# Bias rows made on chip, a reordered first projection, a reordered last tile and unread products in early waits

### What does this kernel compute?

```python
# layer 0: mixture from the conditions, then a projection with routed LoRA (top 1 of 4)
att = softmax(mlp(cond))                       # 128 x 8
agg_w, agg_b = einsum('bk,koi->boi', att, weight), att @ bias_k
y = einsum('boi,bih->boh', agg_w, x) + agg_b[:, :, None]
x = x + y @ W_up.T + lora(y, argmax(y @ gate_w.T + expert_bias))
# layer 1: grouped convolution with context, then a projection with routed LoRA (top 2 of 8)
c = conv1d(x, weight, groups=4) + (cond @ c_weight.T + bias)[:, :, None]
x = x + c @ W_base.T + b_base + lora(c, top2(softmax(c @ W_gate.T)))
```

### What does the change do?

1. The first tile's 128 bias rows are the product of a matrix of ones with att times bias_k, copied from PSUM by ScalarE; the read of the rows from memory covers the others. The second half of W_base is loaded earlier.
2. up(0) runs all high-by-high products of both halves, then the high-by-low and low-by-high ones.
3. In the last tile the eight xq transfers go out on three queues; the two transposed halves of c have separate banks; the base product goes to other banks, gate columns first; the delta is done half by half; the output is stored in two halves on two queues.
4. TensorE runs products of the identity that nobody reads, ahead of its early waits.

```diff
+            dve.tensor_tensor(att_bias[:], attT[:, 0:SPT].unsqueeze(2).to_broadcast([KATT, SPT, C]),
+                              biask_s[:].unsqueeze(1).to_broadcast([KATT, SPT, C]), ALU.mult).then_inc(attbias_ready, 1)
...
+            pe.matmul(ps_turn[:, 0, 0:P], ones8[:], att_bias[:].rearrange("k b o -> k (b o)"), start=True, stop=True)\
+                .then_inc(row0_done, 1)
...
+            act.wait_ge(row0_done, 1)
+            act.activation(rows[:, 0:P], ps_turn[:, 0, 0:P], ACT.Copy).then_inc(row0_ready, 1)
...
             load_base(0)
+            load_base(1)
...
-            sp.dma_start(rows[:, 0:EARLY], rows_dram[0:EARLY].partition_broadcast(P)).then_inc(rows_in[0], 16)
-            load_base(1)
             load_x(1, 1)
+            sp.dma_start(rows[:, P:EARLY], rows_dram[P:EARLY].partition_broadcast(P)).then_inc(rows_in[0], 16)
...
-            dve.wait_ge(rows_in[0], 16)
             y_sum(0)
...
+            def keep_busy(into, count, width):
+                for _ in range(count):
+                    pe.matmul(into[:, 0:width], ident[:], ident[:, 0:width], start=True, stop=True)
+            spare = ps_base[:, 1]
+            keep_busy(spare, 3, P)
             pe.wait_ge(in_cond, 16)
             pe.transpose(ps_mix[:, 0, 0:P], cond_s[:], ident[:]).then_inc(cond_turned, 1)
+            keep_busy(spare, 2, P // 2)
...
+            keep_busy(spare, 3, P // 2)
             pe.wait_ge(att_step, 5)
...
-            pe.wait_ge(fill_lo, LB_FILL)
+            pe.wait_ge(fill_lo, 2)
+            keep_busy(ps_up[:, 0], 3, P)
+            def first_up():
+                halves = ((1, slice(HALF, L0W), upgate_done), (0, slice(0, HALF), up_done))
+                pe.wait_ge(fill_hi, LB_FILL)
+                pe.wait_ge(fill_lo, 2)
+                for j, cols, _ in halves:
+                    for k in range(KC):
+                        pe.matmul(ps_up[:, j, 0:cols.stop - cols.start], y_hi[:, k], up_hi[:, k, cols], start=(k == 0),
+                                  stop=False, skip_group_check=True)
+                pe.wait_ge(fill_lo, LB_FILL)
+                for j, cols, done in halves:
+                    into = ps_up[:, j, 0:cols.stop - cols.start]
+                    for k in range(KC):
+                        pe.matmul(into, y_hi[:, k], up_lo[:, k, cols], start=False, stop=False, skip_group_check=True)
+                    if j == 1:
+                        pe.wait_ge(ylo_done, 1)
+                    for k in range(KC):
+                        mm = pe.matmul(into, y_lo[:, k], up_hi[:, k, cols], start=False, stop=(k == KC - 1),
+                                       skip_group_check=True)
+                    mm.then_inc(done, 1)
...
+                if final(i):
+                    pool.wait_ge(x1_done, 2 * NT)
+                    for b in range(SPT // 2, SPT):
+                        pool.dma_start(xq[:, 1, b], x1s[b * C + CG:(b + 1) * C]).then_inc(xq_last, 16)
...
+            def last_base():
...
+                for into, j, cols, done in ((gate_columns(NT - 1), 0, slice(HALF, L1W), basegate_done),
+                                            (ps_up[:, 0, 0:HALF], 0, slice(0, HALF), None),
+                                            (ps_up[:, 1, 0:HALF], 1, slice(0, HALF), base_done)):
+                    for q in range(NQ):
+                        for w in (base_hi, base_lo):
+                            pe.matmul(into, c_hi[:, q], w[:, q, j, cols], start=(q == 0 and w is base_hi), stop=False,
+                                      skip_group_check=True)
+                    if j == 1:
+                        turn_hw(NT - 1)
+                    pe.wait_ge(clo_done, 2 * NT)
+                    for q in range(NQ):
+                        mm = pe.matmul(into, c_lo[:, q], base_hi[:, q, j, cols], start=False, stop=(q == NQ - 1),
+                                       skip_group_check=True)
...
-                    if last and once(i - 2):
-                        turn_hw(i - 2)
-                    conv(i - 1, 0, turn_hw if once(i - 2) and not last else None)
+                    conv(i - 1, 0, turn_hw if once(i - 2) else None)
```

More of the change, by code:

```diff
@@ L98, in adaln_ffn @@
         rows = sb("rows", [P, B * C])
+        ones8, att_bias = sb("ones8", [KATT, P]), sb("att_bias", [KATT, SPT, C])
         up_hi, up_lo = sb("up_hi", [P, KC, L0W], F32R), sb("up_lo", [P, KC, L0W], F32R)
@@ L144, in adaln_ffn @@
         in_rows, in_b1, in_ebias = sem("in_rows"), sem("in_b1"), sem("in_ebias")
+        ones_ready, attbias_ready, row0_done, row0_ready = (sem("ones_ready"), sem("attbias_ready"),
+                                                            sem("row0_done"), sem("row0_ready"))
         in_up, in_base = [sem("in_up0"), sem("in_up1")], [sem("in_base0"), sem("in_base1")]
@@ L149, in adaln_ffn @@
         xq_in, stored = [sem("xq_in0"), sem("xq_in1")], [sem("stored0"), sem("stored1")]
+        xq_last = sem("xq_last")
         ident_zero, ident_ready, consts_ready = sem("ident_zero"), sem("ident_ready"), sem("consts_ready")
@@ L268, in chunk_major, with turn_bank, turned @@
             return c[:].rearrange("m k (b g o) -> m g b k o", b=SPT, g=GP)[:, gp]
-        def turned(gp):
-            return ps_ct[:, 0, gp * HALF:(gp + 1) * HALF].rearrange("m (b k o) -> m b k o", b=SPT, k=KC)
+        def turn_bank(t, gp):
+            return ps_conv if final(t) and gp == 1 else ps_ct
+        def turned(t, gp):
+            return turn_bank(t, gp)[:, 0, gp * HALF:(gp + 1) * HALF].rearrange("m (b k o) -> m b k o", b=SPT, k=KC)
         def conv_columns(w):
@@ L277, in conv_turns, with final, base_banks, gate_columns @@
             return ps_mix[:, 0].rearrange("k (s g o) -> k s g o", s=WIN, g=GP)
+        def final(t):
+            return isinstance(t, int) and t == NT - 1
+        def base_banks(t):
+            return ps_up if final(t) else ps_base
+        def gate_columns(t):
+            return ps_mix[:, 0, 0:P + E1] if final(t) else ps_base[:, 0, HALF:L1W]
         def columns_of(x):
@@ L290, in mix_columns, with wait_xq @@
             return mix_b[:, :, half * C // 2:(half + 1) * C // 2].rearrange("b i o -> b o i")
+        def wait_xq(eng, t, gp):
+            if final(t) and gp == 1:
+                eng.wait_ge(xq_in[gp], NT * XQ - 16 * SPT // 2)
+                eng.wait_ge(xq_last, 16 * SPT // 2)
+            else:
+                eng.wait_ge(xq_in[gp], (t + 1) * XQ)
         def move_x(eng, gp, b):
@@ L351, in body @@
                     for gp in range(GP):
-                        for b in range(SPT // 2 + gp):
+                        for b in range(SPT // 2 - gp if final(i) else SPT // 2 + gp):
                             move_x(sp, gp, b)
@@ L366, in body @@
                 if once(i - 2):
-                    sp.wait_ge(out_done, (i - 1) * 2)
-                    sp.dma_start(out_rows[bass.ds((i - 2) * P, P), :], ot[:, par]).then_inc(stored[par], 16)
+                    if final(i - 2):
+                        sp.wait_ge(out_done, NT * 2 - 1)
+                        sp.dma_start(out_rows[(NT - 1) * P:NT * P, 0:HALF], ot[:, par, 0:HALF]).then_inc(stored[par], 16)
+                    else:
+                        sp.wait_ge(out_done, (i - 1) * 2)
+                        sp.dma_start(out_rows[bass.ds((i - 2) * P, P), :], ot[:, par]).then_inc(stored[par], 16)
             iterate(sp, body)
             for par in range(2):
-                sp.wait_ge(stored[par], 16 * (NT // 2))
+                sp.wait_ge(stored[par], 16 * (NT // 2) + 16 * par)
         @block.gpsimd
@@ L450, in body @@
                         pool.wait_ge(xqhi_done, 2 * i - 1 + gp)
-                        pool.wait_ge(xq_in[gp], i * XQ)
+                        wait_xq(pool, i - 1, gp)
                         pool.tensor_tensor(xq_lo[:, gp], xq[:, gp], xq_hi[:, gp], ALU.subtract)\
@@ L513, in x_high @@
             def x_high(i, gp):
-                act.wait_ge(xq_in[gp], i * XQ)
+                wait_xq(act, i - 1, gp)
                 after(act, conv_done, 2 * i - 3 + gp)
@@ L598, in body @@
                 if once(i - 1):
-                    act.wait_ge(ct_done, i * 2)
+                    if not final(i - 1):
+                        act.wait_ge(ct_done, i * 2)
                     for gp in range(GP):
-                        act.activation(chunk_major(c_hi, gp), turned(gp), ACT.Copy).then_inc(chi_done, 1)
+                        if final(i - 1):
+                            act.wait_ge(ct_done, i * 2 - 1 + gp)
+                        act.activation(chunk_major(c_hi, gp), turned(i - 1, gp), ACT.Copy).then_inc(chi_done, 1)
                 if once(i):
@@ L606, in body @@
                     for gp in range(GP):
-                        for b in range(SPT // 2 + gp, SPT):
+                        for b in range(1, SPT // 2) if final(i) and gp == 1 else range(SPT // 2 + gp, SPT):
                             move_x(act, gp, b)
@@ L616, in _ @@
             iterate(act, body)
```

(65 more changed lines are left out.)

### What does the profiler show before the change?

One profiled execution on the slowest core, in us unless ns is written; L12 is line 12 of the kernel. 1 busy time (PEld: TensorE's weight loads), 2 busy tenths in 40 slices (PEclk: granted clock), 3 DMA queues, 4 the chain that ended last, 5 costly groups with the idle time before them and its releaser, 6 DMA issues.

```text
span 367.8 us, 9143 instructions
## 1 busy us (share of the span) xinstructions
PE 351.1 (95%) x2593; PEld 344.8 (94%) x2593; DVE 238.3 (65%) x981; ACT 139.6 (38%) x414; POOL 196.3 (53%) x228
## 2 busy tenths in 40 slices
PE   3878999999999999999999999999999999999975
PEld 2778799999999999999999999999999999999974
DVE  3557878666667666666666667666666766766653
ACT  5464434333343333433334333343433333334330
POOL 5576546645555556665445545666545555566430
PEclk9969989999999999999999999999999999999999
DMA  7544439444323322344433233333333333332221
GB/s 160 142 157 119 98 117 175 121 89 86 84 59 57 80 77 74 85 86 86 86 69 74 56 80 76 75 85 86 86 86 79 64 56 80 76 74 57 60 58 59
DMA packets 54301, 31.98 MB, mean 87 GB/s; under 512 B 43868, under 2 KB 44300, under 8 KB 54288
## 3 DMA queue, kind: packets, MB, share of 16 engines
q1 hardware_dynamic: 39632, 27.68, 31.0%
q10 hardware_dynamic: 14416, 3.73, 7.1%
q0 software_dynamic: 240, 0.41, 0.5%
HBM read 14.35 MB, written 8.93 MB: 63 GB/s over the span
## 4 chain that ended last, share of the span: by engine, by line
PE 86%; DVE 4%; DMA 3%; ACT 2%; issue 2%; ACTq 1%; POOL 0%; DVEq 0%; POOLq 0%
PE ps_base L1126 19%; PE ps_up L957 18%; PE ps_base L1131 9%; PE ps_up L962 9%; PE ps_mix L1019 7%; PE ps_conv L979 7%; PE ps_mix L979 6%; PE ps_base L1105 6%; PE ps_up L1004 2%; ACTq L294 1%; DMA rows<-agg_rows 1%; PE ps_turn L988 1%; DMA agg_rows<-agg_b 1%; PE ps_turn L996 1%; DMA xq<-x1s 1%
## 5 line engine op out<-in xcount | busy, mean ns | idle before, releaser
L473 POOL TENSOR_TENSOR y_lo<-y,y_hi 128x512 fp32r<-128x512 f32 x30 | 38.7, 1291 | 118.6 <-ACT y_hi L535 118.6
L1126 PE MATMUL ps_base<-base_hi,c_hi 128*128 128x392 f32 (+1 forms) x256 | 78.2, 322 | 2.1 <-ACT c_hi L602 1.6
L957 PE MATMUL ps_up<-up_hi,y_hi 128*128 128x292 f32 (+1 forms) x256 | 72.9, 307 | 3.0 <-DVE up_lo L642 3.0
L1126 PE MATMUL ps_base<-base_lo,c_hi 128*128 128x392 f32 (+1 forms) x256 | 75.4, 311 | 0.0
L957 PE MATMUL ps_up<-up_lo,y_hi 128*128 128x292 f32 (+1 forms) x256 | 70.7, 297 | 0.0
L452 POOL TENSOR_TENSOR xq_lo<-xq,xq_hi 128x260 fp32r<-128x260 f32 x64 | 47.6, 744 | 25.0 <-ACT xq_hi L517 25.0
L461 POOL TENSOR_TENSOR x1b<-x1s,bbase_s 128x256 f32<-128x256 f32 x64 | 56.6, 912 | 0.0
L957 PEld LDWEIGHTS ps_up<-up_hi,y_hi 128*128 128x128 f32 x256 | 49.8, 195 | 4.0 <-DVE up_lo L642 3.2
L1126 PEld LDWEIGHTS ps_base<-base_hi,c_hi 128*128 128x128 f32 x256 | 48.2, 188 | 2.8 <-DVE ot L780 2.2
L957 PEld LDWEIGHTS ps_up<-up_lo,y_hi 128*128 128x128 f32 x256 | 50.0, 195 | 0.0
L1131 PE MATMUL ps_base<-base_hi,c_lo 128*128 128x392 f32 (+1 forms) x256 | 48.5, 311 | 0.0
(11 more groups left out here) (181 smaller groups left out, 658.4 us busy)
## 6 DMA issues: line engine op xcount, KB each, us to landing
xt<-in_x SPq DMA_DIRECT2D x32, 256.0 KB, 2.7
out_x<-ot SPq DMA_DIRECT2D x32, 256.0 KB, 2.0
xq<-x1s SPq DMA_DIRECT2D x160, 32.5 KB, 2.1
xq<-x1s ACTq DMA_DIRECT2D x96, 32.5 KB, 2.2
rows<-agg_rows SPq DMA_DIRECT2D x2, 597.0 KB, 4.3
wbase_raw<-in_L_ffn_W_base SPq DMA_DIRECT2D x2, 512.0 KB, 7.5
rows<-agg_rows SPq DMA_DIRECT2D x1, 598.0 KB, 4.6
wup_raw<-in_L_ffn_W_up ACTq DMA_DIRECT2D x2, 256.0 KB, 6.0
```

The costliest lines, as they stand in the source:

```text
L473: pool.tensor_tensor(y_lo[:], y32[:], y_hi[:], ALU.subtract).then_inc(ylo_done, 1)
L957: pe.matmul(into, y_hi[:, k], w[:, k, cols], start=(k == 0 and w is up_hi), stop=False, skip_group_check=True)
L1126: pe.matmul(ps_base[:, j, 0:width], c_hi[:, q], w[:, q, j, 0:width], start=(q == 0 and w is base_hi), stop=False, skip_group_check=True)
```

### What were the times without the change?

| | |
|---|---|
| measured | 367.9 us median of 3 (367.82 to 369.98) |
| profiled execution | 369.63 us, span 367.8 us |
| TensorE products, weight loads | 351.1 us (95%), 344.8 us (94%) |
| VectorE, GpSimd, ScalarE busy | 238.3, 196.3, 139.6 us |
| granted TensorE clock, 16 to 20, 20 to 24, 24 to 28, 28 to 32 us | 0.93, 0.50, 0.72, 1.00 |
| TensorE busy in 352 to 360 and 360 to 368 us | 6.31 and 3.94 us of 8 |
| eight 128x128 transposes at 11.53 and at 26.83 us | 1.91 and 1.06 us (the first at a granted clock of 1.00) |

### Did it help?

The kernel needs nearly the same time, 0.42% less.

The changed kernel takes 366.28 us in the median (365.39 to 368.88) where the kernel before takes 368.52 beside it; the ratio is 0.9958, 95% interval 0.9938 to 0.9978. It is faster by 0.2 to 0.6%, which is 0.8 to 2.3 us, and not by the 5.1 us forecast. Two of the twenty executions of before, at 389 and 1182 us, lie far off the others and are left out of the ratio.

What follows compares the result with a forecast made beforehand. The prediction took TensorE to bound the middle and other engines the two ends, where the change acts. It summed 3.3 (first x1) + 0.8 (early transposes) + 1.0 (tail) = 5.1 us, so 362.8 us, range 360.8 to 365.4.

Steps and rivals of the forecast that it cites:

- The bias rows on chip take the read from memory off the path: Start, tile 0: its sum no longer waits for bias rows from memory; first x1 moves about 2.4 us from this.
- Tile 0's sum can start near 16.6 us and up(0) near 18.1: Start: sum near 16.6 us, just after the feature product's end at 16.5; up(0) near 18.1 instead of 20.62.
- little on the early path is lengthened: Start: the added early work was taken to lengthen little on the path; no size of its own was given.
- The unread products speed the early transposes by 0.8 us: Start: identity products may speed up early transposes, which run at half their later rate; 0.8 us more, by estimate.
- Up(0) keeps the full clock, and of that 0.9 us arrives, ScalarE's slack: Start, up(0): full clock without TensorE's 3 us idle, saving some 2.5 us; ScalarE's 0.92 us slack lets 0.9 arrive.
- The start brings 4.1 us: Start: first x1 earlier by 2.4 + 0.9 = 3.3 us, and 0.8 us more from faster early transposes.
- The tail brings 1.0 us: Last tile: c_hi 0.8 us earlier, gate up to another 1.2; less hw's later transpose and twelve weight loads; 1.0 counted.
- Twelve narrow gate products let the gate come earlier: Last tile's base product: gate columns first brings the gate forward by up to another 1.2 us.
- Three queues for the last transfers: Last tile's xq transfers: three queues, with the split transposes, should bring the last c_hi forward by 0.8 us.

### Why was the prediction right in direction and wrong in size?

The forecast was 362.8 us, a range of 360.8 to 365.4, and 0.72 for faster by over 1%. Measured were 366.28 us against 368.52, ratio 0.9958: faster, by under 1%, and outside the range. By the traces the start brought 2.7 us of the 4.1 forecast for it, and the tail cost 0.7 where 1.0 had been counted as gain: 1.4 and 1.7 us are missing.

**Main cause.** The gain comes from the start, where the first x1 (layer 0's output for tile 0) moved from 28.13 to 25.41 us. It fell short of the forecast mainly because the last tile's xq transfers, which the forecast took to keep their duration, landed about 2 us later: from x1 to xq_hi, the first step that needs them, it took 5.97 us instead of 3.81. They were late because a 16 KB packet of the instruction queue fell among them; the unread products had lengthened TensorE's instruction stream and moved it there. With those products taken out the packet came 9.6 us after x1, the wait was 3.97 us and the kernel took 363.57 us, ratio 0.9899. With as many instructions that only wait in their place the packet was back, the wait was 5.74 us and the time 365.21. With all the products and a still longer stream the packet was past before x1, and the wait was 3.93 us. In each of the five kernels with the packet among the transfers, 62 of the 64 steps in which the awaited transfers land came within 4 us of x1, and the last two 1.2 to 2 us behind; in the three others all 64 came within 4 us.

The Trainium skill, in "Runtime: NRT & Kernel Launch", section "Instruction fetch mechanics", says that an engine's instructions come in 16 KiB blocks of 256 instructions over a DMA queue of its own, and that the cost of crossing a block is mostly hidden. The traces agree on the queue and the size for TensorE (packets of 16,384 bytes on queue q8); the cost was not hidden here, about 1.7 us in the tail (18.6 us from x1 to the end with waits in place of the products, 16.9 without either).

Point by point:

- *The bias rows on chip take the read from memory off the path.* Right: with the rows read back from memory the kernel took 367.16 us, ratio 1.0004, and the first x1 came at 26.82 us instead of 25.41.
- *Tile 0's sum can start near 16.6 us and up(0) near 18.1.* Too early: they started at 17.56 and 19.00. The step that failed is that little on the early path is lengthened. att_b, the end of the early products, came 1.33 us later than before: with the unread products taken out it came 0.80 us earlier (12.31 instead of 13.11), and the product of the bias rows takes 0.59 us on the chain.
- *The unread products speed the early transposes by 0.8 us.* Wrong: eight took 1.91 us as before (the later ones take 1.04 us; the forecast had 1.06). Nor do they settle the rate of the products of mix(0): these took 1.19 us in the changed kernel and 1.85 without the unread products, but 1.81 with the unread products and the rows from memory, and 1.16 with waits in place of the products. With the xq transfers on two queues the clock rose as early as about 5 us; from 8 to 12 us the granted clock was 0.56 again, and the first eight transposes still took 1.91 us. With waits instead of products, the first x1 came 0.5 us earlier (24.89).
- *Up(0) keeps the full clock, and of that 0.9 us arrives, ScalarE's slack.* Right, and a little more arrived: the granted clock was 1.00 from 20 to 24 us where it was 0.50, and from y_hi, the high part of the sum, to x1 it took 7.12 us instead of 8.35, 1.2 us less. Without the unread products the granted clock was 1.00 there as well: TensorE stood idle only 0.44 us ahead of up(0), not 3.
- *The start brings 4.1 us.* It brought 2.7: 1.5 at y_hi, where the sum and the transposes had been given 3.2, and 1.2 after it, where 0.9 had been.
- *The tail brings 1.0 us.* It cost 0.7. The step that failed is the unspoken one that the transfers take as long as before: the last c_hi, meant to come 0.8 us earlier, came 9.75 us after x1 instead of 8.44. From the landed transfer to the end the tail did better, 12.9 us instead of 14.4; with the transfers on time, in the run without the unread products, x1 to the end was 16.9 us against 18.2.
- *Twelve narrow gate products let the gate come earlier.* Right: from the first of them to the gate's maximum it took 1.57 us (355.89 to 357.46), against 2.42 for the wide ones (358.84 to 361.26): 0.85 us of the up to 1.2 forecast.
- *Three queues for the last transfers.* No gain in time is shown: with two queues again the kernel took 365.70 us. The packet fell among the transfers in both. Where it did not, the second half of xq_hi came 5.44 us after x1 with two queues (before) and 5.13 and 5.27 us with three, and the first half no earlier.

How the packet holds the transfers up can be read in part. In the changed kernel 2 of the 64 awaited landing steps were late and 1 of the 32 of GpSimd's two transfers (5.79 us after x1, the others by 3.79), and the last two of the 64 packets of GpSimd's queue started only when the packet had ended; that fits one of the sixteen DMA engines held by the packet, but the profile does not name the engine of a packet. The earlier store of tile 29 is not the cause: it went out 2.65 and 2.67 us after x1 without the unread products and with the longer stream too, and there the wait was 3.97 and 3.93 us. Where the packet lay is known for one profiled execution of each kernel; that the others had it in the same place is not shown, though their times fit.

### What carries over to other kernels?

Work added at the start of a program can cost time at its end, through nothing but the length of the instruction stream: when a tail waits longer than before for an unchanged transfer, look for instruction packets in the DMA queues of that stretch before blaming the transfer's own queue. Products added to keep TensorE busy belong where no ready work stands behind them, and they are worth their instructions only if the stage they guard would otherwise fall to half clock; here, once TensorE's wait ahead of up(0) was 0.44 us, it did not. Before summing gains at a start, list which engine ends each wait after the change: here TensorE's early products, and then ScalarE's chain, set the times.

### What did the runs show of the hardware?

- One 16 KB instruction packet among eight transfers of 32.5 KB went with 1.6 to 2.2 us more until the awaited ones had landed, in all five kernels where it fell there, and in none of the three where it did not.
- An instruction of TensorE that only waits on semaphores already up took 0.106 us: some 64 in a row took 6.9 us at one place and 6.7 at another.
- The early transposes ran at half rate although the profile gives a granted clock of 1.00 for that stretch: eight took 1.91 us, the same as in a run whose granted clock from 8 to 16 us is given as 0.56 to 0.59 (with the xq transfers on two queues again), and 1.04 us later on. The rate doubled only at about 16.3 us in the changed kernel, at 17.3 without the unread products and at 15.8 with waits in their place. Ahead of its first change the row of granted clock must be checked against the products' durations.
